# The orders of steps of five engines and the PSUM banks of a decoder layer laid out anew

## The edit

The five order strings hold the same steps as before, in other orders, and many PSUM banks differ. No instruction, size or wait rule is changed. The strings run to 241 lines; these are the beginnings of each, which the prediction speaks of.

```diff
 SP_ORDER = """
-lw0.0 lw0.1 lw0.3 lw1.3 lw0.2 lw1.0 lw1.1 lw2.3 lw1.2 lw2.0 lc0 lw2.2 lw2.1 bi lw3 lx1 sm lg0 lg1 sk0.0.0.1 sk0.0.0.0
-sk0.0.0.3 sk0.0.0.2 sk0.0.1.0 sk0.0.1.2 sk0.0.1.3 sk0.0.1.1 lx2 lg2 lr0 lg3 lr1 sk0.1.0.3 sk0.1.0.2 sh0.0.0 sk0.1.0.0
-sk0.1.0.1 lg4 lg5 lx3 sh0.0.1 lg6 sk0.1.1.0 sk0.1.1.1 sk0.1.1.2 sk0.1.1.3 sh0.1.0 lg7 lg8 sh0.1.1 sk1.0.0.2 sk1.0.0.1
...
+lw0.1 lw0.0 lw0.3 lw1.2 lw2.0 lw1.0 lw2.3 lw0.2 lw1.3 lw1.1 lw2.2 lw2.1 sm lc0 lw3 lx1 bi lg0 lg1 lr1 lr0 sk0.0.0.1
+sk0.0.0.2 sk0.0.0.0 sk0.0.1.3 sk0.0.0.3 sk0.0.1.0 sk0.0.1.2 lg2 sk0.0.1.1 lx2 lg3 sh0.0.0 sk0.1.0.2 sk0.1.0.3
+sk0.1.0.1 sk0.1.0.0 lg4 lg5 sh0.0.1 lg6 sk0.1.1.1 sk0.1.1.2 sk0.1.1.0 sk0.1.1.3 lx3 sh0.1.0 lg7 lg8 lg9 sh0.1.1
...
 """
...
 PE_ORDER = """
-qp qk0.0.3@3 qk0.0.1@1 qk0.0.0@0 qk0.0.2@2 va0.0.0@4 va0.0.1@2 cp0.0@4 cp0.1@3 bv@2 en0.0@3 mx0.0.0.0@4 en0.2@2
-mx0.0.1.0@1 en0.1@0 mx0.0.0.2@5 mx0.0.1.1@4 mx0.0.0.1@6 qk0.1.0@3 qk0.1.1@5 mx0.0.3.2@4 mx0.0.3.0@3 mx0.0.2.0@1
-mx0.0.1.2@6 qk0.1.3@0 nm0.0.0@6 mx0.0.2.1@5 qk0.1.2@1 mx0.0.2.2@6 va0.1.0@5 mx0.0.3.1@3 va0.1.1@6 st0.0.0.0@3
-mx0.1.0.0@4 st0.0.0.1@0 st0.0.1.0@5 st0.0.1.1@1 st0.0.0.2@7 mx0.1.0.3@3 mx0.1.0.2@4 mx0.1.0.6@0 mx0.1.0.5@6
...
+qp qk0.0.1@1 qk0.0.0@0 qk0.0.3@3 cp0.0@4 qk0.0.2@2 va0.0.0@0 cp0.1@4 va0.0.1@2 bv@0 en0.1@2 mx0.0.1.0@4 en0.2@3
+mx0.0.0.0@0 en0.0@1 mx0.0.1.1@5 mx0.0.0.1@6 mx0.0.0.2@7 qk0.1.0@0 mx0.0.1.2@7 qk0.1.1@6 nm0.0.0@7 mx0.0.2.1@5
+mx0.0.3.1@0 qk0.1.2@4 mx0.0.2.0@6 qk0.1.3@7 mx0.0.3.2@5 mx0.0.2.2@4 mx0.0.3.0@6 va0.1.0@2 st0.0.0.0@6 st0.0.0.1@0
+va0.1.1@4 nm0.0.1@2 mx0.1.1.3@5 mx0.1.0.1@0 mx0.1.0.0@6 mx0.1.0.2@7 st0.0.0.2@1 st0.0.1.0@4 mx0.1.0.3@2 mx0.1.0.5@1
...
 """
...
 ACT_ORDER = """
-lx0 xs0.0.0 ws0.0 xs0.0.1 ws0.1 ws0.2 ws0.3 ws1.0 ws1.1 ws1.2 ws1.3 ws2.0 cs0.0 cs0.1 ws2.1 ws2.2 ws2.3 qk0.0.0
-qk0.0.1 qk0.0.2 ws3 qk0.0.3 va0.0.0 wx bv va0.0.1 cp0.0 sg0 cp0.1 xs0.1.0 xs0.1.1 sg1 en0.0 en0.1 qk0.1.0 ez0.0
-qk0.1.1 ez0.1 nm0.0.0 sg2 qk0.1.2 qk0.1.3 sg3 va0.1.0 va0.1.1 st0.0.0.0 st0.0.0.1 st0.0.0.2 xs1.0.0 xs1.0.1 hi0.0.0.0
-st0.0.1.0 hi0.0.0.1 nm0.0.1 hi0.0.0.2 sg4 hi0.0.1.0 st0.0.1.1 st0.0.1.2 sg5 ov0.0.0 hi0.0.1.1 ta0.0 hi0.0.1.2 nm0.1.0
...
+lx0 xs0.0.0 xs0.0.1 ws0.0 ws0.1 ws0.2 ws0.3 ws1.0 ws1.1 ws1.2 ws1.3 ws2.0 ws2.1 ws2.2 ws2.3 wx bv cs0.0 cs0.1 ws3
+qk0.0.0 qk0.0.1 cp0.0 sg0 qk0.0.2 qk0.0.3 va0.0.0 sg1 cp0.1 va0.0.1 xs0.1.0 xs0.1.1 en0.0 ez0.0 qk0.1.0 qk0.1.1
+nm0.0.0 en0.1 sg2 qk0.1.2 ez0.1 qk0.1.3 sg3 va0.1.0 st0.0.0.0 st0.0.0.1 hi0.0.0.0 hi0.0.0.1 va0.1.1 nm0.0.1 st0.0.0.2
+xs1.0.0 st0.0.1.0 hi0.0.0.2 xs1.0.1 st0.0.1.1 hi0.0.1.0 sg4 hi0.0.1.1 st0.0.1.2 sg5 hi0.0.1.2 st0.0.2.0 ta0.0
...
 """
...
 DVE_ORDER = """
-k0 xs0.0.0 ws0.0 xs0.0.1 ws0.1 ws0.2 ws0.3 ws1.0 ws1.1 ws1.2 ws1.3 ws2.0 ws2.1 ws2.2 ws2.3 qk0.0.0 qk0.0.1 qk0.0.2 ws3
-qk0.0.3 va0.0.0 wx bv va0.0.1 cp0.0 cp0.1 bo en0.0 mx0.0.0.0 en0.1 mx0.0.0.1 mx0.0.0.2 mx0.0.1.0 mx0.0.1.1 ez0.0 en0.2
-qk0.1.0 ez0.1 qk0.1.1 mx0.0.1.2 mx0.0.2.0 mx0.0.2.1 nm0.0.0 mx0.0.2.2 mx0.0.3.0 qk0.1.2 qk0.1.3 mx0.0.3.1 mx0.0.3.2
-va0.1.0 mx0.1.0.0 va0.1.1 mx0.1.0.1 mx0.1.0.2 mx0.1.0.3 mx0.1.0.4 mx0.1.0.5 nm0.0.1 mx0.1.0.6 mx0.1.0.7 mx0.1.1.0
...
+k0 xs0.0.0 xs0.0.1 ws0.0 ws0.1 ws0.2 ws0.3 ws1.0 ws1.1 wx ws1.2 ws1.3 ws2.0 ws2.1 ws2.2 ws2.3 ws3 bv qk0.0.0 qk0.0.1
+cp0.0 qk0.0.2 qk0.0.3 va0.0.0 cp0.1 va0.0.1 bo mx0.0.0.0 en0.0 mx0.0.0.1 mx0.0.0.2 ez0.0 mx0.0.1.0 mx0.0.1.1 mx0.0.1.2
+qk0.1.0 en0.1 en0.2 nm0.0.0 qk0.1.1 ez0.1 mx0.0.2.0 mx0.0.2.1 qk0.1.2 mx0.0.2.2 mx0.0.3.0 mx0.0.3.1 qk0.1.3 mx0.0.3.2
+va0.1.0 va0.1.1 nm0.0.1 mx0.1.0.0 mx0.1.0.1 mx0.1.0.2 mx0.1.0.3 mx0.1.0.4 mx0.1.0.5 mx0.1.0.6 mx0.1.0.7 mx0.1.1.0
...
 """
...
 POOL_ORDER = """
-k0 k1 cs0.0 kb cs0.1 xs0.1.0 xs0.1.1 rb0.0.0 rb0.0.1 rb0.1.0 rb0.1.1 st0.0.0.0 st0.0.0.1 st0.0.0.2 xs1.0.0 xs1.0.1
-lo0.0.0.0 st0.0.1.0 lo0.0.0.1 lo0.0.0.2 st0.0.1.1 lo0.0.1.0 st0.0.1.2 lo0.0.1.1 lo0.0.1.2 st0.0.2.0 st0.0.2.1
-lo0.0.2.0 lo0.0.2.1 st0.0.2.2 st0.0.3.0 st0.0.3.1 lo0.0.2.2 lo0.0.3.0 lo0.0.3.1 st0.0.3.2 st0.1.0.0 st0.1.0.1
...
+k0 k1 cs0.0 cs0.1 kb xs0.1.0 xs0.1.1 rb0.0.0 rb0.0.1 rb0.1.0 rb0.1.1 st0.0.0.0 st0.0.0.1 lo0.0.0.0 lo0.0.0.1 st0.0.0.2
+xs1.0.0 st0.0.1.0 lo0.0.0.2 st0.0.1.1 lo0.0.1.0 xs1.0.1 lo0.0.1.1 st0.0.1.2 lo0.0.1.2 st0.0.2.0 st0.0.2.1 st0.0.2.2
+lo0.0.2.0 st0.0.3.0 st0.0.3.1 lo0.0.2.1 lo0.0.2.2 st0.0.3.2 lo0.0.3.0 lo0.0.3.1 lo0.0.3.2 st0.1.0.0 st0.1.0.1
...
 """
```

More of the change, by code:

```diff
@@ L119 @@
[L119 to L123, removed]
@@ new lines @@
+pv0.0.0.1@2 nm0.1.0@5 pv0.0.0.2@2 pv0.0.0.3@2 pv0.0.1.0@7 st0.0.3.2@6 qk1.0.0@0 mx0.1.2.2@5 mx0.1.3.1@4 mx0.1.2.1@3
+mx0.1.2.0@1 mx0.1.2.3@2 pv0.0.1.1@7 pv0.0.1.2@7 pv0.0.1.3@7 mx0.1.2.4@1 mx0.1.2.7@3 mx0.1.3.7@6 mx0.1.2.6@5
+mx0.1.2.5@2 pv0.0.2.0@1 pv0.0.2.1@1 pv0.0.2.2@1 pv0.0.2.3@1 st0.1.0.2@2 st0.1.1.0@5 st0.1.0.0@3 st0.1.0.3@7
+st0.1.1.1@3 mx0.1.3.0@2 st0.1.0.1@1 mx0.1.3.2@2 mx0.1.3.5@1 st0.1.0.4@0 mx0.1.3.3@7 mx0.1.3.6@4 mx0.1.3.4@2
+st0.1.0.5@0 st0.1.0.6@7 qk1.0.1@5 nm0.1.1@6 st0.1.1.5@4 st0.1.1.4@1 st0.1.1.3@3 pv0.0.3.0@0 pv0.0.3.1@0 pv0.0.3.2@0
@@ new lines @@
+st0.1.1.2@2 pv0.0.3.3@0 pv0.1.0.0@1 pv0.1.0.1@1 st0.1.1.6@6 pv0.1.0.2@1 pv0.1.0.3@1 qk1.0.2@5 st0.1.2.2@3 st0.1.2.4@2
+qk1.0.3@0 en0.3@6 ta0.1@5 st0.1.2.5@4 st0.1.2.0@1 st0.1.2.6@7 st0.1.2.1@3 st0.1.2.3@0 to0.0.1@1 pv0.1.1.0@5
+pv0.1.1.1@5 pv0.1.1.2@5 to0.0.0@2 st0.1.3.2@3 mx1.0.0.0@6 pv0.1.1.3@5 st0.1.3.1@6 op0.0.0@2 mx1.0.0.1@4 pv0.1.2.0@0
+pv0.1.2.1@0 pv0.1.2.2@0 pv0.1.2.3@0 st0.1.3.5@4 st0.1.3.0@3 ta0.3@7 tx0.0.0@2 ta0.2@5 st0.1.3.4@3 st0.1.3.3@0
+va1.0.1@6 op0.0.1@5 mx1.0.0.2@4 mx1.0.1.0@0 st0.1.3.6@7 xm0.0.0@3 tx0.0.1@4 pv0.1.3.0@0 pv0.1.3.1@0 mx1.0.1.2@7
@@ new lines @@
+qk1.1.3@3 ta1.0@7 mx1.1.1.0@5 ta1.1@0 mx1.1.1.1@2 st1.0.1.1@4 dn0.0.0.1@1 mx1.1.1.2@2 st1.0.1.0@5 mx1.1.1.4@3
+gg0.0.6@6 gg0.0.7@5 pv1.0.0.0@4 pv1.0.0.1@4 pv1.0.0.2@4 pv1.0.0.3@4 st1.0.1.2@2 dn0.0.0.2@1 uu0.0.6@2 mx1.1.1.5@6
+en1.2@0 mx1.1.1.7@5 dn0.0.1.0@7 pv1.0.1.0@2 pv1.0.1.1@2 pv1.0.1.2@2 pv1.0.1.3@2 mx1.1.1.6@4 mx1.1.1.3@0 dn0.0.1.1@7
+mx1.1.2.0@3 ta1.2@0 uu0.0.7@6 mx1.1.2.1@5 st1.0.2.1@4 dn0.0.1.2@7 mx1.1.2.3@6 ib1@5 st1.0.2.0@3 st1.0.2.2@2
+dn0.0.0.3@1 st1.0.3.0@2 en1.3@4 tq0.1.1@3 tq0.1.0@1 nm1.1.0@0 mx1.1.2.2@5 dn0.0.1.3@7 mx1.1.2.6@0 mx1.1.2.5@1
@@ new lines @@
+mx1.1.2.4@5 mx1.1.3.0@4 st1.0.3.1@6 mx1.1.2.7@2 gg0.1.2@3 pv1.0.2.0@7 ta1.3@6 pv1.0.2.1@7 pv1.0.2.2@7 pv1.0.2.3@7
+gg0.1.0@5 uu0.1.1@1 gg0.1.1@2 uu0.1.0@4 uu0.1.2@6 va1.1.0@0 gg0.1.5@4 st1.0.3.2@1 uu0.1.3@2 mx1.1.3.2@0 mx1.1.3.1@1
+st1.1.0.2@7 gg0.1.3@5 va1.1.1@1 st1.1.1.3@7 mx1.1.3.3@3 gg0.1.4@6 pv1.0.3.0@5 pv1.0.3.1@5 pv1.0.3.2@5 pv1.0.3.3@5
+mx1.1.3.4@2 mx1.1.3.5@3 uu0.1.4@0 mx1.1.3.6@2 dn0.1.0.0@1 st1.1.0.6@2 st1.1.0.0@3 dn0.1.0.1@1 to1.0.1@5 to1.0.0@3
+qk2.0.0@0 st1.1.0.1@5 st1.1.0.3@3 op1.0.0@4 st1.1.0.5@0 uu0.1.7@5 tx1.0.0@4 pv1.1.0.0@3 pv1.1.0.1@3 uu0.1.5@6
@@ new lines @@
+st1.1.0.4@0 op1.0.1@2 dn0.1.1.0@6 tx1.0.1@2 pv1.1.0.2@3 pv1.1.0.3@3 st1.1.1.1@0 st1.1.1.2@4 dn0.1.0.2@1 st1.1.1.0@3
+gg0.1.6@2 gg0.1.7@4 mx1.1.3.7@0 st1.1.1.4@7 st1.1.1.5@3 dn0.1.1.1@6 nm1.1.1@2 st1.1.1.6@0 uu0.1.6@4 qk2.0.2@7
+pv1.1.1.0@0 st1.1.2.0@5 st1.1.2.4@4 st1.1.2.1@2 st1.1.3.6@3 dn0.1.0.3@1 st1.1.2.3@4 st1.1.2.5@2 st1.1.3.1@5
+pv1.1.1.1@0 pv1.1.1.2@0 pv1.1.1.3@0 st1.1.2.2@1 dn0.1.1.2@6 qk2.0.1@0 pv1.1.2.0@2 st1.1.3.0@4 dn0.1.1.3@6 st1.1.3.3@5
+st1.1.3.2@0 st1.1.3.4@4 pv1.1.2.1@2 pv1.1.2.2@2 st1.1.3.5@6 st1.1.2.6@4 qk2.0.3@1 pv1.1.2.3@2 pv1.1.3.0@0 xm1.0.0@4
@@ new lines @@
+mx2.0.0.1@2 mx2.0.1.1@5 va2.0.1@1 mx2.0.1.2@6 mx2.0.0.0@3 mx2.0.1.0@4 mx2.0.0.2@7 pv1.1.3.1@0 pv1.1.3.2@0 pv1.1.3.3@0
+va2.0.0@3 mx2.0.3.1@0 mx2.0.2.1@4 to1.1.1@7 to1.1.0@5 xm1.0.1@2 mx2.0.2.2@7 mx2.0.3.2@5 mx2.0.2.0@1 mx2.0.3.0@3
+nm2.0.0@6 op1.1.0@2 op1.1.1@1 st2.0.1.1@3 st2.0.0.0@2 tx1.1.0@7 qk2.1.0@4 tx1.1.1@0 st2.0.0.1@1 st2.0.1.0@2 qk2.1.1@6
+tq1.0.0@4 qk2.1.3@1 st2.0.0.2@6 qk2.1.2@4 nm2.0.1@3 xm1.1.0@2 mx2.1.0.0@3 mx2.1.0.1@4 xm1.1.1@0 mx2.1.0.3@2 tq1.0.1@3
+mx2.1.1.0@1 st2.0.1.2@6 mx2.1.0.2@4 mx2.1.0.7@7 mx2.1.0.4@5 uu1.0.0@3 mx2.1.0.5@6 gg1.0.0@0 ib2@4 uu1.0.2@2
@@ new lines @@
+mx2.1.0.6@4 st2.0.2.0@6 gg1.0.1@5 st2.0.2.1@6 cp2.0@4 cp2.1@6 mx2.1.1.3@1 st2.0.2.2@0 uu1.0.1@5 mx2.1.1.2@3
+mx2.1.1.1@0 gg1.0.2@4 gg1.0.3@5 st2.0.3.0@0 en2.0@6 st2.0.3.1@3 mx2.1.1.4@0 dn1.0.1.0@1 uu1.0.3@0 mx2.1.1.5@4
+gg1.0.4@3 pv2.0.0.0@7 pv2.0.0.1@7 pv2.0.0.2@7 pv2.0.0.3@7 mx2.1.1.6@4 gg1.0.5@6 mx2.1.2.1@2 mx2.1.1.7@0 dn1.0.0.0@5
+nm2.1.0@0 ta2.0@4 dn1.0.0.1@5 dn1.0.1.1@1 en2.1@0 uu1.0.4@3 uu1.0.5@6 mx2.1.2.0@7 mx2.1.2.2@4 gg1.0.7@0 en2.2@3
+gg1.0.6@7 ta2.1@2 uu1.0.7@6 dn1.0.0.2@5 uu1.0.6@4 st2.0.3.2@2 en2.3@7 mx2.1.2.5@0 mx2.1.2.6@3 mx2.1.2.4@2 mx2.1.2.3@4
@@ new lines @@
+dn1.0.1.2@1 st2.1.0.1@4 dn1.0.0.3@5 st2.1.0.0@3 pv2.0.1.0@0 tq1.1.0@2 dn1.0.1.3@1 mx2.1.2.7@4 st2.1.0.2@2 mx2.1.3.1@3
+pv2.0.1.1@0 pv2.0.1.2@0 pv2.0.1.3@0 mx2.1.3.0@5 ib3@7 va2.1.0@6 st2.1.0.5@4 ta2.2@7 pv2.0.2.0@2 pv2.0.2.1@2
+mx2.1.3.2@0 mx2.1.3.3@1 pv2.0.2.2@2 pv2.0.2.3@2 pv2.0.3.0@5 st2.1.0.4@3 pv2.0.3.1@5 pv2.0.3.2@5 st2.1.0.3@0
+pv2.0.3.3@5 ta2.3@3 tq1.1.1@7 va2.1.1@1 gg1.1.2@7 gg1.1.0@6 gg1.1.1@5 pv2.1.0.0@1 pv2.1.0.1@1 pv2.1.0.2@1 uu1.1.0@4
```

(38 more changed lines are left out.)

332 lines of the change are left out of this document (130 added, 202 removed).

## The computation

```python
# x (4, 512, 512), ctx (4, 512, 256), float32; 16 heads of 32; hidden 2048
def attn(X):                              # causal self-attention
    Q = (X @ Wq.T + bq) * scale           # per head
    K = (X @ Wk.T + bk) * scale
    V = X @ Wv.T + bv
    attn = softmax(where(causal, Q @ K.T, -inf))
    return (attn @ V) @ Wo.T + bo
def xattn(rows, features):                # per batch entry
    query, key = features @ Wq.T + bq, features @ Wk.T + bk
    return rows @ softmax(query @ key.T).T
def ffn(x):
    xq = activation_quant(rms_norm(x))    # 8 bits per row
    p = silu(xq @ sign(W_g).T) * (xq @ sign(W_u).T)
    return p @ sign(W_d).T
x = layernorm(x + attn(x))
x = layernorm(x + xattn(x, ctx))
x = layernorm(x + ffn(x))
```

## Where the time went without the edit

| what | value |
|---|---|
| median of 3 runs | 644.89 us |
| the profiled execution, its own time | 643.53 us |
| its span in the profile | 641.8 us |
| TensorE matmuls busy | 610.5 us (95%) |
| TensorE weight loads busy | 414.8 us (65%) |
| VectorE busy | 522.9 us (81%) |
| ScalarE busy | 417.3 us (65%) |
| GpSimd busy | 339.7 us (53%) |
| mean granted clock of TensorE | 0.984 |
| TensorE in the chain that ended last | 58% |

### One profiled run, no edit

One profiled execution on the slowest core, in us unless ns is written; L12 is line 12 of the kernel. 1 busy time (PEld: TensorE's weight loads), 2 busy tenths in 40 slices (PEclk: granted clock), 3 DMA queues, 4 the chain that ended last, 5 costly groups with the idle time before them and its releaser, 6 DMA issues.

```text
span 641.8 us, 14312 instructions
## 1 busy us (share of the span) xinstructions
PE 610.5 (95%) x5356; PEld 414.8 (65%) x5356; DVE 522.9 (81%) x1376; ACT 417.3 (65%) x789; POOL 339.7 (53%) x472
## 2 busy tenths in 40 slices
...
DMA packets 31461, 45.63 MB, mean 71 GB/s; under 512 B 5664, under 2 KB 22560, under 8 KB 29856
## 3 DMA queue, kind: packets, MB, share of 16 engines
...
## 4 chain that ended last, share of the span: by engine, by line
PE 58%; DVE 14%; SPq 9%; ACT 7%; DMA 4%; POOL 4%; issue 3%; POOLq 0%; ACTq 0%; DVEq 0%
PE ps_b L672 20%; PE ps_b L840 13%; PE ps_b L855 12%; SPq L634 8%; PE ps_b L746 4%; PE ps_b L767 3%; DVE ps_b L1118 3%; PE ps_b L776 2%; DMA st<-qk 2%; PE ps_b L729 2%; DVE qk L1100 1%; DMA hp<-in_sgT_dram 1%; ACT ps_b L950 1%; PE ps_b L725 1%; ACT ph L949 1%
## 5 line engine op out<-in xcount | busy, mean ns | idle before, releaser
L1320 POOL TENSOR_TENSOR ph<-p,ph 128x512 f16<-128x512 f32 x96 | 110.1, 1161 | 42.2 <-ACT ph L873 41.9
L1118 DVE CUSTOM_DVE_ANT_0 ps_b<-ps_b,future 128x256 f32<-128x256 f32 (+3 forms) x256 | 118.6, 518 | 14.4 <-PE ps_b L729 10.2
L840 PE MATMUL ps_b<-xqT,sg 128*128 128x256 f16 x1024 | 124.6, 272 | 0.1
L855 PE MATMUL ps_b<-sd,hp 128*128 128x512 fp8e4 x512 | 119.4, 379 | 0.0
L1316 POOL TENSOR_TENSOR hp<-gt,hp 128x512 f16<-128x512 f32 x64 | 73.7, 1159 | 86.3 <-ACT hp L873 86.0
L840 PEld LDWEIGHTS ps_b<-xqT,sg 128*128 128x128 fp8e4 x1024 | 98.2, 98 | 17.1 <-DVE gt L1231 0.7
L672 PE MATMUL ps_b<-xhl,wh 128*128 128x256 f16 x480 | 83.0, 273 | 0.8 <-DVE tops L1118 0.5
L855 PEld LDWEIGHTS ps_b<-sd,hp 128*128 128x128 f16 x512 | 49.0, 98 | 50.0 <-POOL hp L1316 0.7
L1277 POOL TENSOR_SCALAR_AFFINE_SELECT p<-p 128x256 f32<-128x256 f32 (+1 forms) x96 | 45.9, 490 | 49.9 <-ACT p L936 49.3
L936 ACT ACTIVATE p<-ps_b 128x512 f32<-128x512 f32 x96 | 54.7, 603 | 22.4 <-PE ps_b L746 21.8
L672 PE MATMUL ps_b<-xhl,wl 128*128 128x256 f16 x240 | 65.4, 272 | 0.0
...
## 6 DMA issues: line engine op xcount, KB each, us to landing
...
```

Source lines behind the costliest of these rows:

```text
L840: ins = pe.matmul(ps[:, a * HALF:(a + 1) * HALF], sg[:, ("gg", "uu").index(name), c, ht * P:(ht + 1) * P], xqT[:, c, :], start=c == 0, sto ...
L855: ins = pe.matmul(ps[:, :], hp[:, (UNITS * s + n) % HP_SLOTS, h, a, t * P:(t + 1) * P], sd[:, ht, :], start=ht == h == 0, stop=ht == HT - ...
L1118: ins = dve.tensor_tensor_reduce(scores, scores, future[:, S - width:S], 1.0, -3e38, ALU.add, ALU.max, tops[:, g // 2, j:j + 1, g % 2, qt ...
L1320: pool.tensor_tensor(out_, in_, hi, ALU.subtract).then_inc(signal, 1)
```

## On the chip

About level: a run takes 0.37% less time than it did.

The kernel after took 642.86 us (median of 20 runs, 639.74 to 647.07), the kernel before 645.23 us on the same chip (20 runs). The ratio is 0.9963, interval 0.9946 to 0.9981: a little faster, by 2.4 us. One of the 20 runs of before took 1262.15 us and is left out of the ratio. The profiled execution of after took 640.43 us, 2.4 us under its own median, so its trace shows one of the quicker executions.

The account below looks back on a forecast made before the run. The prediction took TensorE to bound the kernel, its matmuls filling 610.5 of 641.8 us. The start's -2.2 + 4.5 + 1 = +3.3 us, cut to about +1.5 with the middle at zero, gave 646.5 us, range 637 to 656.

Parts of the forecast that it names:

- The wait of 2.2 us for the cross-attention weights: At the start: TensorE's wait for the low part of these weights was to go, -2.2 us.
- The values product shares a bank with the first copy and waits 4 to 5 us behind the fourth weight split: At the start: TensorE was to idle from near 20.5 to near 25 us, counted as +4.5 us.
- Stacking 4 us later, so 1 us at the first maxima: Stacking transfers, begun at 20.70 us before, were to start some 4 us later; first maxima might wait about 1 us more.
- Together +3.3 us for the start: Sum of the start's terms: -2.2 + 4.5 + 1 = +3.3 us.
- some should come back: Of the start's +3.3 us about +1.5 was kept, as the fourth matrix may land earlier than it was used.
- I count the middle as zero on average.: Behind the start: most steps only swap with near neighbours, so no net change was counted.
- a better interleave worth 6 us net: Rival in the middle and low-clock stretch: saves 6 us net, ending at 639 us; faster by over 0.2% had 0.34.
- The low clock from 60 to 65 us, some 2.5 us: Clock 0.50 at 60 to 65 us, a loss of some 2.5 us, which may grow or shrink with the gaps.

## Afterwards

### Why the prediction had the wrong sign

The prediction summed what the start would lose and counted everything behind it as zero on average. It said 646.5 us, slower by 1.5; measured were 642.86 us against 645.23, ratio 0.9963 (0.9946 to 0.9981). The time lies inside its range of 637 to 656 us, its direction is wrong.

**The main cause of the faster time** is that the new layout of everything behind 130 us makes TensorE lose less, more than the start costs. Lost time here is the time on the clock less what the issued matmuls need at full clock. From 303 us to the end six traces of the new order lost 6.7 to 7.5 us, three of the old one 10.1 to 10.5: 3.1 us. A kernel with the old layout up to 303 us and the new one behind took 642.84 us beside 645.6 of before, ratio 0.9939 (0.9918 to 0.996), so this half alone is worth the whole gain. It is idle time in the main: the waits of TensorE there add up to 6.4 us in the old order and to 3.6 and 2.9 in two traces of the new one. From 130 to 303 us the old order lost 6.7 to 7.3 us; the new one lost 2.6 to 2.9 in four traces, 4.2 us less, and 6.8, 8.5 and 9.5 in three others; two of these have a joint of both layouts in this part, which alone made 2.90 of the 9.5 us.

**Why the middle gives its part only in some executions.** In the new SyncE order a load of input rows stands directly behind an output store and ahead of the stacking transfers of keys and queries. The load waits for the store to land. In the profiled execution of after it went out 2.3 us after the store and TensorE waited 0.17 us for the stacks. In three kernels with the same order the store landed in 4.4 to 4.7 us, the load went out 4.4 to 4.8 us after it, and TensorE stood for 2.4 to 2.8 us until the sixth stacking transfer had landed, 0.09 us ahead of the product. In the one with the old first ten steps this was 2.83 us, and behind it twelve products took 4.43 us instead of 2.75, at a granted clock of 0.62. With the row load moved behind the four stacks the wait was gone in three traces and the part lost 2.6 to 2.8 us. In two of them the store landed in 2.3 us anyway; in the third it took 3.8 us and TensorE still had no wait, which is what shows that the move helps. By time the move alone is not shown: the kernel took 641.48 us, ratio 0.9938 (0.9914 to 0.9962), 0.9963 (0.9946 to 0.9981) without it. By parts, the start gives +3.6, the middle −4.2 or nearly 0 (6.8 against 7.0 us), the end −3.1: about −3.7 us with a quick landing, near +0.3 with a late one. The measured median, −2.4 us, lies between. That the spread of after's runs, 639.7 to 647.1 us, comes from this landing is possible but not shown: only one of them has a trace, and 19 runs of the kernel before in one series, whose queue order keeps half of the stacking transfers ahead of the load, ran from 642.7 to 648.3 us.

Point by point, as the prediction had it:

- *The wait of 2.2 us for the cross-attention weights goes.* Right: nothing waits for them in after.
- *The values product shares a bank with the first copy and waits 4 to 5 us behind the fourth weight split.* Right in kind, mis-sized: 2.42 us, at 26.41 us. The rest was already lost. The first matmul starts at 8.07 us instead of 6.53. ScalarE then waits 2.42 us, to 10.14, for a chunk of the first weight that the new queue loads late, and TensorE stands for another 0.70 us at 17.35. The start was late before it came to this wait, and the prediction did not look at the first 18 us.
- *Stacking 4 us later, so 1 us at the first maxima.* Stacking began 6.4 us later (27.08 against 20.70 us), but in neither trace does TensorE wait between 35 and 52 us: this term was 0.
- *Together +3.3 us for the start.* Near by luck, as a sum of partly wrong terms: five traces of the new start lost 14.8 to 16.4 us, six of the old one 11.2 to 13.7, means 16.0 and 12.4, so +3.6 us. Cutting it to +1.5 because "some should come back" is not borne out by the traces: of two kernels that differ in the start alone, the later start lost 4.0 us more there and 3.4 in all. Their times, 641.48 and 639.33 us on one chip, are 2.15 us apart with overlapping intervals of their ratios, so the runs don't settle how much comes back.
- *"I count the middle as zero on average."* This is the step that failed. It put the change behind the start at nothing without a reckoning. Behind 130 us the old layout lost 17.8 us in idle time and slow matmuls, the new one 10.1. The prediction named the way it could go, a better interleave worth 6 us net, as the strongest rival, and took it for the less likely.
- *The low clock from 60 to 65 us, some 2.5 us.* It was 0.50 and became 0.95, while from 80 to 160 us it went from 1.00 to 0.98. From 35 to 130 us old and new orders both scatter, 16.1 to 20.9 and 17.0 to 20.3 us, so none of the gain can be put there.

What a local wait is worth was tested too. In the kernel before, three products that spread quantisation steps were moved behind the one or two steps that followed them. That took away idle times of 3.9 us, and 2.45 us of new ones came: 1.40 at a flip that needed the same late chain of VectorE, and 1.05 at two steps that open the bank which the moved product had just filled, a cost of the edit itself. The time was 644.49 us against 644.84, ratio 0.999 (0.9965 to 1.0015). So it does not show that such waits can't be won, only that a step moved without its bank wins little. The new layout has no wait ahead of these three products. Two of them are the 2.8 us of waiting for VectorE's diagonal tile behind 303 us, nearly the size of that half's gain; the third is 1.1 us of the middle, beside 3.0 us there for stacks. That these are the waits that the new layout lost is read from the lists; which swaps of the strings and banks did it was not separated.

Two kernels with the halves the other way round came out at 652.85 and, with the row load moved and one bank changed, 647.52 us, more than the parts account for. At the joint of the first the cross product opened the bank of the step just ahead of it and stood for 2.90 us, and the twelve products behind it took 1.7 us longer; at that of the second, products stood 2.0 us for a stacking transfer. A mixed layout carries a cost of its own, and the size of a part is better read from the part's lost time in the trace than from the time of such a kernel.
